# A wait for GpSimd's shift transfers on SP's half of the group two places ahead

### Which function is being tuned?

```
x = x + conv0(norm(x))      # 1x1 convolution to 32 channels, then the gram of channel pairs
t = t + experts0(norm(t))   # 2 of 8 experts for each image
x = x + conv1(norm(x))      # 3x3 convolution
t = t + experts1(norm(t))   # 2 of 8 experts for each token
```

```
a = relu(bn(w11 @ x0))                    # 32 channels
a = a / max(sum(|a|), 1e-12)
gram = a[:, i] * a[:, j]  for all i < j   # 496 products at every pixel
y = relu(bn(w12 @ gram))
out = wfc @ concat(y, x0) + bfc
```

### What does the change do?

POOL gets one more wait ahead of each group from the third on: that SP's two transfers of the group two places ahead in line have landed. The semaphore is `moved_in` of that group's slot, and the count is that of the slot's use (32 for each use). No instruction is added, removed or moved on any engine; the new waits ride on the first POOL transfer of groups 2 to 23.

```
             for c in range(NCH):
                 for t in range(GT):
+                    behind = GT * c + t - 2
+                    if behind >= 0:
+                        pool.wait_ge(moved_in[behind % SLOTS], 32 * (behind // SLOTS + 1))
                     shift_group(pool, moved_sw, c, t, (2, 3))
```

### What does the profiler show before the change?

How to read it: one execution, slowest core, us unless ns; L and a number is a source line. 1 busy time by engine, 2 the same in 40 slices (tenths; PEclk the granted TensorE clock), 3 DMA queues, 4 the chain that set the end, 5 groups by cost and what they waited for, 6 DMA issues and landing times.

```text
span 330.9 us, 6793 instructions
## 1 busy us (share of the span) xinstructions
PE 296.1 (90%) x2568; PEld 159.4 (48%) x2568; DVE 161.2 (49%) x378; ACT 169.4 (51%) x328; POOL 37.8 (11%) x78
## 2 busy tenths in 40 slices
PE   3968999799697999899998899999999999999993
PEld 2732534365474456796886434433333333333441
DVE  0425785583641175737775333933344433444433
ACT  3441153315346735525314465566667777777772
POOL 7084074200045000000000000000000000000000
PEclk9995999999787999699979999999999999999999
DMA  7587778880000000000000199300029950610000
GB/s 208 181 186 173 169 167 179 190 283 0 0 2 0 0 3 3 0 2 0 2 0 1 37 216 206 64 2 0 0 53 200 224 110 2 125 35 3 13 22 18
DMA packets 12240, 25.46 MB, mean 77 GB/s; under 512 B 2448, under 2 KB 4656, under 8 KB 12080
## 3 DMA queue, kind: packets, MB, share of 16 engines
q1 hardware_dynamic: 10352, 20.01, 25.9%
q0 software_dynamic: 1536, 4.43, 6.5%
q10 hardware_dynamic: 320, 0.59, 0.6%
HBM read 14.55 MB, written 1.33 MB: 48 GB/s over the span
## 4 chain that ended last, share of the span: by engine, by line
PE 70%; ACT 8%; DVE 6%; DMA 6%; issue 5%; SPq 3%; DVEq 1%; ACTq 0%
PE PS L760 18%; PE PS L738 16%; PE PS L692 7%; DMA moved<-amp 5%; PE PS L482 4%; PE PS L515 4%; SPq L382 3%; PE PS L490 3%; PE PS L569 3%; PE PS L646 3%; PE PS L504 3%; PE PS L664 2%; ACT h L909 2%; DVE D L1233 2%; ACT amp L909 1%
## 5 line engine op out<-in xcount | busy, mean ns | idle before, releaser
L738 PE MATMUL PS<-N,late 64*64 64x512 f32 (+1 forms) x640 | 78.2, 549 | 0.2 <-DVE yraw L1178 0.2
L909 ACT ACTIVATE amp<-PS,late 128x512 f32<-128x512 f32 (+1 forms) x80 | 47.2, 641 | 25.0 <-PE PS L738 24.6
L909 ACT ACTIVATE h<-PS,late 128x512 f32<-128x512 f32 (+1 forms) x80 | 47.2, 641 | 16.7 <-PE PS L738 16.3
L738 PEld LDWEIGHTS PS<-N,late 64*64 64x64 f32 x640 | 26.9, 133 | 33.7 <-issue 31.8
L760 PE MATMUL PS<-h,late 64*64 64x512 f32 (+1 forms) x320 | 39.6, 556 | 2.2 <-DVE D L1233 1.3
L760 PE MATMUL PS<-amp,late 64*64 64x512 f32 (+1 forms) x320 | 39.2, 552 | 0.7 <-ACT amp L909 0.3
L1071 DVE TENSOR_TENSOR h<-moved,amp 128x384 f32<-128x384 f32 x48 | 24.3, 544 | 17.7 <-DMA moved<-amp 8.2
L1233 DVE SCALAR_TENSOR_TENSOR D<-PS,late,moved 128x512 f32<-128x512 f32 (+1 forms) x24 | 14.8, 657 | 35.9 <-PE PS L760 35.9
L1233 DVE SCALAR_TENSOR_TENSOR D<-PS,late,img 128x512 f32<-128x512 f32 x16 | 11.3, 746 | 34.9 <-PE PS L760 30.2
L382 POOL DMA_DIRECT2D moved<-amp x48 | 23.7, 502 | 30.1 <-ACT amp L828 29.6
L692 PE MATMUL PS<-img,conv_hl 128*128 128x288 f32 x144 | 24.8, 337 | 2.2 <-DVE amp L1163 2.2
(11 more groups left out here) (142 smaller groups left out, 319.6 us busy)
## 6 DMA issues: line engine op xcount, KB each, us to landing
moved<-amp SPq DMA_DIRECT2D x48, 96.0 KB, 4.1
img<-gates_hbm SPq DMA_DIRECT2D x4, 1024.0 KB, 13.9
moved<-amp POOLq DMA_DIRECT2D x42, 96.0 KB, 4.3
moved<-gates_hbm SPq DMA_DIRECT2D x4, 512.0 KB, 7.3
moved<-gates_hbm SPq DMA_DIRECT2D x2, 1024.0 KB, 10.0
late<-late_in SPq DMA_DIRECT2D x1, 1852.0 KB, 7.5
moved<-gates_hbm SPq DMA_DIRECT2D x4, 256.0 KB, 4.8
mix<-mix_in SPq DMA_DIRECT2D x1, 897.0 KB, 8.6
```

Of the source, the lines that this page charges most:

```text
L738: mm = pe.matmul(PS[64 * r:64 * r + 64, 2 * (n % RING) + half, 0:w], L("w1")[rows, u:u + 64], N[rows, a:a + w], start=True, stop=True, ski ...
L909: act.activation(hid(n, half)[:, 0:w], PS[:, 2 * (n % RING) + half, 0:w], ACT.Gelu, bias=L("b1")[:, BLOCKS * g + b:BLOCKS * g + b + 1]).th ...
```

### How long did it take before?

| what | value |
|---|---|
| median of 3 runs | 331.59 us (330.18 to 332.7) |
| the profiled execution's own time | 332.67 us |
| its span | 330.9 us |
| PE busy | 296.1 us (90%) |
| ACT busy | 169.4 us (51%) |
| DVE busy | 161.2 us (49%) |
| POOL busy | 37.8 us (11%) |
| shares of the chain that ended last | PE 70%, ACT 8%, DVE 6%, DMA 6%, issue 5%, SP's queue 3% |

### What happened to the run time?

The edit saved 1.6% of the run time.

| | before | changed |
|---|---|---|
| median, 13 runs each | 331.67 us (329.41 to 336.68) | 327.17 us (323.6 to 331.05) |
| the profiled execution | 332.67 us, span 330.9 | 327.63 us, span 325.8 |
| mean granted clock in it | 0.957 | 0.970 |

The ratio of the changed kernel to the one before is 0.9839, with a 95% interval of 0.9804 to 0.9873: 1.6% faster. (Ratios leave out disturbed executions, those over 1.5% above the fastest of their kernel; medians hold all.) A second set of runs gave 0.9854 (0.9772 to 0.9936), from 3 and 10 executions.

A forecast was written before the change was run, and what follows sets the result against it. Transfers were taken to bound the gram stage, DVE waiting for SP's halves. DVE's last product 6.2 us earlier, less 0.7 for other steps, gave 5.5 us: median 331.59 to 326.1 us, range 322.7 to 331.6.

The forecast's parts named there:

- rival B: Gram transfers run fuller than forecast, 1.83 us a group: about 8.7 us gained, 322.9 us; chance 0.14.
- The waits bind and cost nothing on POOL: POOL's new waits bind at once, group 2 slipping by 1.8 us, and cost nothing since POOL idles between bursts.
- The first stall: At the gram's start, SP's group 1 lands at 21.9 instead of 25.04: 3.1 us less for DVE, `l1 1` and `amplify 2`.
- The clock in the gram: PE's clock of 0.53 from 26.4 to 33 us should mostly recover once the stall shrinks: up to 3.1 us.
- The pace: Gram groups complete in order at 1.98 us each, group 23 at 65.4; DVE's last product ends 6.2 us sooner.
- this tail: After the gram's last landing, two DVE products follow with their start, 1.2 us.
- POOL's lag: POOL's half of the last gram group adds 1.0 us, as it starts only at SP's landing two groups back.
- the prediction's own signs of being wrong: In the gram: rate under 165 GB/s, DVE waiting mainly for POOL's halves, or last groups landing 3 us behind SP's.
- Rival A: Only the order of gram transfers changes, last landing stays at 69.5: about 2.4 us gained, 329.2 us; chance 0.21.
- Rival C: POOL has too little in flight from group 2 on, rate falls to 150 GB/s: 5.2 us slower, 336.8; chance 0.09.
- Rival D: The load of `late` meets POOL's halves of groups 22 and 23: costs 3 us, leaving 329.1 us; chance 0.07.
- After 75 us all passes through.: Behind the gram all is a serial chain with the router, so the gram's gain passes through to the end.

The follow-up runs named there:

- load held back: SP issues the load of `late` only once POOL's last two groups have landed: on the kernel before 0.9947, on the changed kernel 0.9812.
- delayed: The kernel before with five extra ACT copies into an unused buffer right behind the gram: ratio 1.0135, from only 2 executions.
- waits from group 8 on: The changed kernel with POOL's new waits on groups 8 to 23 alone: ratio 0.9924 to the kernel before.
- again: A repeat of the changed kernel with no edit, for a second trace: ratio 0.9854 to the kernel before, median 329.88 us.
- waits on groups 2 to 7: The changed kernel with POOL's new waits on groups 2 to 7 alone: ratio 0.9935 to the kernel before.
- lag of three: The changed kernel with POOL waiting for SP's half of the group three places ahead instead of two: ratio 0.9797 to the kernel before, median 325.17 us.
- lag of one: The changed kernel with POOL waiting for SP's half of the group just ahead instead of two places ahead: ratio 1.0116 to the kernel before.
- tie to POOL's own landings: The changed kernel with POOL waiting for its own half of the group two places ahead instead of SP's: ratio 1.0185 to the kernel before.

### Why was the prediction right, step by step?

The time was right: 5.5 us were forecast, 4.5 came between the medians (1.6% by the ratio, 5.3 us), and the range held it (its lower end, 322.7, should be the 322.9 of rival B). Its path was right in part, and some of the agreement is luck: terms that were too large met a gain that wasn't in the sum.

- *The waits bind and cost nothing on POOL.* Right: mostly pairs, not bursts of eight, and 22.3 us of idle POOL that nobody pays for.
- *The first stall.* The landing came out, at 22.4 against the forecast 21.9, and `amplify 2` started 2.6 us sooner, but most of this gain belongs to the one trace of the kernel before. From SP's first issue to the landing of group 1 it took 9.3 us there. In three other traces without the early waits it took 7.4, 7.0 and 7.2 (load held back, delayed, waits from group 8 on); with them 6.3, 7.2, 6.1 and 6.3 (changed, again, load held back, waits on groups 2 to 7). So the term of 3.1 us is nearer 1.3 by the means. The waits on the first groups alone keep only 0.65% of the 1.5 to 1.6%.
- *The clock in the gram.* Wrong as a certainty. In the first trace the halved stretch moved from 26.4 to 33 back to 33 to 41 us and took back most of what had been won; in the repeat it didn't occur. The term of 3.1 us is one that some executions get. Over the traces the halved clock in the gram is 6.8 to 10.2 us in the four without the later waits, and 0 to 6.8 us in the seven with them at a lag of two or three.
- *The pace.* Nearly right: forecast 1.98 us for a group. In the repeat it is (68.5 - 23.4) / 22 = 2.05, in the lag of three (67.6 - 23.4) / 22 = 2.01, in the first trace (65.6 - 22.4) / 20 = 2.16 up to group 21. The first trace of the kernel before has (69.5 - 25.0) / 22 = 2.02 as well, which would mean that the waits change nothing. But it starts from the late 25.0 and ends with landings of SP 0.4 to 0.7 us apart, and up to group 21 it has 2.13. The three others without the later waits have 2.20, 2.26 and 2.18. The rate agrees: 164 to 178 GB/s from 20 to 60 us without the later waits, 181 to 188 with them, and at 36 to 44 us, where the earlier trace rows had 146, it is 139 in the second trace of the gram of before, and 168 and 184 in the two traces of the changed kernel. What the waits change too is what is left after the last landing: 4.3 us before (73.8 - 69.5), 1.3 in the repeat (69.8 - 68.5) and 1.1 in the lag of three (2.9 to 4.3 in the four traces without the later waits, 1.1 to 1.8 in the seven with them). With groups complete in order, DVE isn't left with a pile at the end. The prediction had this tail right, at 1.2. The last `products` ended at 74.3 and 71.1, not near 69.6.
- *POOL's lag.* Forecast as 1.0 us, from a landing time of POOL of 3.6 to 5.7 (the 3.6 of the earlier trace rows is SP's); in the repeat POOL's last half landed 0.2 us behind SP's (68.5 and 68.3), in the first trace 3.1 us (72.2 and 69.1). There the prediction's own signs of being wrong, last groups 3 us behind SP's and DVE waiting mainly for POOL's halves, both came true, and the time held all the same. The lag of one (1.0116) and the tie to POOL's own landings (1.0185) fit the view that this is where the change can lose: whichever half comes last sets the time, though in both the load of `late` fell on POOL's last transfers too. A lag of two seems near that edge and a lag of three off it; their times can't be told apart.
- *Rival A* (order alone, 329.2): its premise, a rate that stays, did not hold: 164 to 175 GB/s in the three traces with the gram of before, 181 and 187 in the changed kernel. Its end of DVE's products, 70.7 us, is near that of the repeat, 69.8. The rule from the Trainium skill that stood with it (DMA: Bandwidth & Descriptors, the section on issuing engines not being separate DMA queues) isn't contradicted: the engines stood busy for 0.76 to 0.79 of 20 to 60 us before and for 0.82 and 0.84 in the changed kernel, so the rate rose with the time in which they had work. The tie to POOL's own, 185 GB/s and yet the slowest, agrees with it.
- *Rival C* (slower, by a falling rate): slower kernels exist, but by lateness of one half, not by rate; at lag one the core moves 186 GB/s.
- *Rival D* (the load in the way): seen in three traces. In the first one, the load was issued at 64.4 and POOL's last transfer at 64.7 took 7.42 us; in the lag of one 6.96, in the tie to POOL's own 8.92. The price against 4.5 us in the repeat is 3 us, as it had been put. It doesn't come in every execution.
- *"After 75 us all passes through."* This is the step that failed. The part behind the gram was taken to be of fixed length. It took 4.3 us less in the first trace, 3.0 in the repeat, and it does so with the time at the halved clock. In the first trace the loss in the gram and this gain about cancelled, which is why the sum came out there; that is luck, as no term of the sum stands for it.

What stays open is why the changed kernels get fewer halved stretches behind the gram. The stretch at 135 us of the kernel before and that at 132.6 of the changed one have the same work ahead of them and differ, as far as the trace shows, only in when they come, so the position seems to matter. It isn't simply earlier is better: tied to POOL's own, the gram ended 5.3 us later than before, with 11.0 us at the halved clock behind it instead of 20.4. The delays were to test that, but made holes of their own.

### What carries over to other kernels?

When two queues bring the two halves of one thing, the consumer gets it at the pace of the later half; tie the faster queue to the other's progress, with enough lag that its own landing time (up to 5.7 us here, against 2 us for a group) stays hidden: lags of two and three groups gained, one or a tie to itself was worse than nothing. Look at what the first queue issues next: a large load behind its last small transfer can fall on the other queue's last one once the two run in step. And don't book what follows a stage as constant, nor one trace as the kernel, least of all that of the kernel before: here its `amplify 2` started 1.6 us later than in the next trace of the same gram.

### What did the runs show of the hardware?

- A POOL transfer of at most 96 KB that was issued within 3 us behind SP's load of 1852 KB took 6.4 to 8.9 us to land (7.42 in the first trace of the changed kernel, 6.44 and 6.96 in the lag of one, 7.15 and 8.92 in the tie to POOL's own). Of those that had landed before the load was issued, none took over 5.13, 5.43 and 4.54 us in the same three traces. Shift transfers alone can do as much: the longest of SP's in the first trace of the kernel before took 7.8 us with no load in flight. The load itself took 11.6 us in the first trace of the changed kernel and 7.5 in the kernel before. The Trainium skill has each DMA engine take turns between the queues that have work for it (DMA: Bandwidth & Descriptors, section on queues, rings and completion order), which these numbers agree with.

```profile
L401 SPq DMA_DIRECT2D late<-late_in x1: 1447/1447/1447, 64.4 to 64.4; - x1
...
DMA to landing us min/median/max: 11.6/11.6/11.6
```

- The granted clock can differ, 0.52 against 1.00, over the same matmuls with the same work ahead of them, 2.4 us apart in time.
- Two executions of the same kernel ended the same stage 3.2 us apart (74.3 and 71.1), with the halved clock in one and not in the other.
- Two executions with the same gram, that of the kernel before, had the landing of group 1 at 25.0 and 23.4 us and ended it at 75.1 and 76.1.
